# The last image of a deformable-attention kernel: score steps in another order, and the last tile attended in two parts

## What was changed

It has four pieces. The score steps of the last image go in another order, held in `STEPS`: early steps of heads 0 and 1, then the late steps of heads 0 and 1, and only then the early steps of head 2, its late steps, and the same of head 3. Two steps, not 18, stand ahead of the last attend. The early steps of heads 2 and 3 move into units 1 and 3 of the attention. The last attend works on three groups as soon as their 24 transfers are there, and then on the fourth, with every operation done twice on narrower tiles. On DVE, the experts of image 2 move behind the attend of tile 5. The row of maxima of the next head is put in front of the last block of the first unit (was: second block of the second unit), and ACT copies it at block 1 (was: 4).

```diff
+ORDER = ((1, 0), (1, 1), (0, 0), (0, 1), (1, 2), (0, 2), (1, 3), (0, 3))
+STEPS = [(early, h, i) for early, h in ORDER for i in range(EARLY_STEPS if early else LATE_STEPS)]
+STEP_OF = {step: n for n, step in enumerate(STEPS)}
...
-                ).then_inc(gathered[h], 16)
+                ).then_inc(gathered[h][j >= FIRST], 16)
...
-                    if row is not None and m == 4:
+                    if row is not None and m == 1:
                         keep_row(c, row)
...
+            NEXT_SCORES = [[(0, h + 1, i) for i in steps] for h in range(NH - 1)
+                           for steps in [(0, 1), (2,), (3,), (4,), (5,), (6,)] + [()] * 10]
+            for h in range(NH - 2):
+                for m, steps in ((3, (0, 1)), (4, (2, 3)), (5, (4, 5)), (6, (6, 7)), (7, (8,))):
+                    NEXT_SCORES[h * 2 * T + T + m] = [(1, h + 2, i) for i in steps]
...
-                        if not apart and h < NH - 1 and (hf, m) == (1, 1):
+                        if not apart and h < NH - 1 and (hf, m) == (0, T - 1):
                             maxima_row(c, h + 1)
...
+            def attend_last():
+                t, h, S = TILES - 1, (TILES - 1) % 2, (TILES - 1) * (S2 - 1)
+                finish_sum(3, T - 1)
+                ...
+                for part, (g0, g1) in enumerate(((0, G - 1), (G - 1, G))):
+                    ...
+                    await_group(3, t, part)
+                    ch.link(V.tensor_tensor(terms..., keys, qdesk[:, g0:g1]..., ALU.mult))
+                    ch.link(V.tensor_reduce(kd[:, js, :]..., terms, AX.X, ALU.add))
+                    ...
+                    dve.wait_ge(s["exp_ready"], t + part + 1)
+                    ...
+                    ch.link(V.tensor_tensor(terms, vals, wdesk[:, js, :]..., ALU.mult))
+                    ch.link(V.tensor_reduce(otok[:, T - 1, :]...[:, g0:g1], terms..., AX.X, ALU.add))
...
-                heads(2, 3, 1)
+                for h in range(NH):
+                    maxima(2, h)
+                    attend(3, 1 + h)
+                routed = route(2)
                 attend(3, 5)
+                experts(2, *routed)
                 finish_sum(3, 6)
...
-                late_maxima(0, 18)
-                attend(3, 7)
+                late_maxima(0, 2)
+                attend_last()
...
             def tail():
-                A = NH * EARLY_STEPS
+                A = STEP_OF[0, 0, 0]
...
-                for h in range(1, NH):
-                    late_maxima(A + h * LATE_STEPS, A + (h + 1) * LATE_STEPS)
-                    late_row(h)
+                for early, h in ORDER[ORDER.index((0, 0)) + 1:]:
+                    first = STEP_OF[early, h, 0]
+                    late_maxima(first, first + (EARLY_STEPS if early else LATE_STEPS))
+                    if not early:
+                        late_row(h)
```

More of the change, by code:

```diff
@@ L48 @@
 EARLY_STEPS, LATE_STEPS = T - 2 + (T - 2) // 2, 4 + (T - 2) // 2
+FIRST = (G - 1) * K2
 FETCHED = tuple(j for j in range(GK) if j not in WHOLE)
 STACKS = 2 * NH
+ORDER = ((1, 0), (1, 1), (0, 0), (0, 1), (1, 2), (0, 2), (1, 3), (0, 3))
+STEPS = [(early, h, i) for early, h in ORDER for i in range(EARLY_STEPS if early else LATE_STEPS)]
+STEP_OF = {step: n for n, step in enumerate(STEPS)}
 PACK = [
@@ L281, in build @@
         rowi_ready sel_loaded sel_ready positions_ready steps1 act_mark pe_mark dve_mark slot_ready pool_start
-        gathered0 gathered1 shifted exp_ready steps2 stage2_done o_transposed oT_ready proj_ready x1_ready sums1
+        first_gathered0 first_gathered1 last_gathered0 last_gathered1 shifted exp_ready steps2 stage2_done o_transposed oT_ready proj_ready x1_ready sums1
         var1_ready std1_ready tn_ready tn_transposed tT_ready q_done k_done v_done parts1 parts2 parts3
@@ L291, in build @@
         s = {n: sem(n) for n in names}
-        gathered = [s["gathered0"], s["gathered1"]]
+        gathered = [(s["first_gathered%d" % h], s["last_gathered%d" % h]) for h in range(2)]
         entries_written = [s["entries_written0"], s["entries_written1"]]
@@ L503, in softmax_exp, with last_softmax_exp @@
                 act.activation(ex[:, :], sc[:, :], ACT.Exp).then_inc(s["exp_ready"], 1)
+            def last_softmax_exp():
+                for part, js in enumerate((slice(0, FIRST), slice(FIRST, GK))):
+                    act.wait_ge(s["shifted"], TILES + part)
+                    act.activation(ex[:, js], sc[:, js], ACT.Exp).then_inc(s["exp_ready"], 1)
             def layer_norm(c, sums, var, std):
@@ L715, in turn3 @@
                 late_stacks(0)
-                sampling(31)
+                last_softmax_exp()
             def tail():
@@ L1062, in late_score @@
             def late_score(n):
-                early = n < NH * EARLY_STEPS
-                h, i = divmod(n, EARLY_STEPS) if early else divmod(n - NH * EARLY_STEPS, LATE_STEPS)
-                if n in (0, NH * EARLY_STEPS):
+                early, h, i = STEPS[n]
+                rows = len([1 for before, _, _ in STEPS[:n] if not before]) // LATE_STEPS
+                if n in (0, STEP_OF[0, 0, 0]):
                     hold(pe, s["stack_kept"], 3 * (STACKS - 1) + (NH if early else NH + 1), s["pe_mark"])
                     hold(pe, s["kstack_kept"], 3 + (NH if early else NH + 1), s["pe_mark"])
-                if not early and i == 0 and h:
-                    hold(pe, s["row_kept"], 3 * NH + h + 1, s["pe_mark"])
+                if i == 0 and rows:
+                    hold(pe, s["row_kept"], 3 * NH + rows + 1, s["pe_mark"])
                 if n >= 2:
@@ L1107, in late_image @@
                     late_stack(0, h)
-                late_scores(0, 20)
+                late_scores(0, 4)
                 late_project(1)
-                late_scores(20, 21)
+                late_scores(4, 5)
                 late_output(1)
-                late_scores(21, 27)
+                late_scores(5, 12)
                 late_turn(1)
-                late_scores(27, 29)
+                late_scores(12, 14)
                 late_queries(1)
-                late_scores(29, 33)
+                late_scores(14, 18)
                 late_parts(1)
@@ L1119, in late_image @@
                 late_stack(1, 1)
-                late_scores(33, A + 3)
+                late_scores(A, A + 3)
                 late_stack(1, 2)
@@ L1127, in late_image @@
                 hold(pe, s["kstack_kept"], 3 + 2 * NH, s["pe_mark"])
-            NEXT_SCORES = [(0, 1), (2,), (3,), (4,), (5,), (6,)] + [()] * 10
+            NEXT_SCORES = [[(0, h + 1, i) for i in steps] for h in range(NH - 1)
[3 more added lines that the diff above has]
+                    NEXT_SCORES[h * 2 * T + T + m] = [(1, h + 2, i) for i in steps]
             def attention(c, tb=None, apart=True):
@@ L1175, in attention @@
                         if not apart and h < NH - 1:
-                            for i in NEXT_SCORES[hf * T + m]:
-                                late_score(NH * EARLY_STEPS + (h + 1) * LATE_STEPS + i)
+                            for step in NEXT_SCORES[u * T + m]:
+                                late_score(STEP_OF[step])
                         hold(pe, s["probs_ready"], c * (UNITS * T) + u * T + m + 1, s["pe_mark"])
@@ L1418, in finish_sum, with await_group @@
                 dve.wait_ge(s["steps2"], (b * T + tile) * (S2 - 1))
+            def await_group(b, t, last_group):
+                n = G - 1 if not last_group else 1
+                pair, first = t // 2 + 1, T // 2
+                count = pair * n * K2 if b == 0 else first * n * K2 + (pair - first) * n * (K2 - 1)
+                dve.wait_ge(gathered[t % 2][last_group], 16 * count)
+            def attend_last():
+                t, h, S = TILES - 1, (TILES - 1) % 2, (TILES - 1) * (S2 - 1)
+                finish_sum(3, T - 1)
+                ch = Chain(dve, s["steps2"], S)
+                ch.link(V.tensor_copy(qdesk, qtok[:, t:t + 1, :].rearrange("p o (g c) -> p (o g) c", g=G)))
+                dve.wait_ge(entry_loaded[h], (t // 2 - T // 2) * 16 + 16)
+                for part, (g0, g1) in enumerate(((0, G - 1), (G - 1, G))):
+                    ng, js = g1 - g0, slice(g0 * K2, g1 * K2)
+                    nb = nbr[:, h, js, :].rearrange("p j (k n) -> p (j k) n", k=4)
+                    keys = nb[:, :, 0:HC].rearrange("p (g j) c -> p g j c", g=ng)
+                    vals = nb[:, :, HC:2 * HC]
+                    terms = prod.rearrange("p (j c) -> p j c", c=HC)[:, g0 * 4 * K2:g1 * 4 * K2]
+                    cwt = cw[:, t, js, :]
+                    mt = msk[:, t:t + 1, :].to_broadcast([P, ng, K2])
+                    by_g = lambda a: a[:, js].rearrange("p (g j) -> p g j", g=ng)
+                    top, total = small[:, 192 + g0:192 + g1], small[:, 196 + g0:196 + g1]
+                    await_group(3, t, part)
+                    ch.link(V.tensor_tensor(terms.rearrange("p (g j) c -> p g j c", g=ng), keys,
```

(43 more changed lines are left out.)

## The computation

```python
# stage 1: deformable neighbourhood attention, G=4 groups, K2=9 taps each
off  = conv1x1(pconv(q_img, pconv_off_w[i]), w_off[i], b_off[i])
k, v = deform_sample(kv[0, :, i], off, mask, ...), deform_sample(kv[1, :, i], off, mask, ...)
attn = softmax(einsum('bgnc,bgckn->bgnk', q * SCALE, k_all))     # over the 9 taps of a group
x    = x + einsum('bgnk,bgckn->bgnc', attn, v_all) @ w_proj + b_proj
# stage 2: full attention, 4 heads of 16, 1024 tokens of an image
att  = softmax(q @ k.T * scale);  t = t + (att @ v) @ W_proj + b_proj
# stage 3: 8 experts, the top 2 by the router
p, i = top_k(softmax(ln(t) @ router_w + router_b), 2)
t    = t + sum over the two of p * (ln(t) @ expert_w[i] + expert_b[i])
```

## The kernel as it stood

| what | value |
|---|---|
| median of three runs | 1606.58 us (1602.32 to 1607.02) |
| profiled execution, its own time | 1601.91 us |
| span of its trace | 1600.1 us |
| busy: PE, DVE, ACT, POOL | 69%, 55%, 28%, 65% |
| experts of image 2 on DVE (L1578 to L1583) | 1368.27 to 1381.30 us |
| attend of tile 5 of the last image (L1433 to L1409) | 1381.67 to 1392.77 us |
| last attend (L1433 to L1465) | 1448.88 to 1463.77 us |
| first block of unit 0 (L1181) | 1494.06 us |
| granted clock of PE, 1490 to 1508 us and 1508 to 1524 us | 0.50 and 0.92 of full |

### Its profile

The page is one execution under the profiler, slowest core; times in us unless marked ns, Lnnn a source line. Parts: engine busy times, 40 slices in busy tenths (PEclk is TensorE's granted clock), DMA queues, the critical chain, the costliest instruction groups (busy, mean ns, idle before and its releaser), DMA issues.

```text
span 1600.1 us, 14912 instructions
## 1 busy us (share of the span) xinstructions
PE 1108.7 (69%) x5214; PEld 542.4 (34%) x5229; DVE 874.5 (55%) x1351; ACT 452.6 (28%) x727; POOL 1037.8 (65%) x1080
## 2 busy tenths in 40 slices
PE   3877877867748557666657866877766667565887
PEld 1526444543334423222333321533432213241213
DVE  5325468256644547552755762566566553768415
ACT  2323312222113123223134323222143223031461
POOL 7077777777777777777777777746777777770000
PEclk9978887968868857878676887778787778585697
DMA  4113222322222312222211211212212211210000
GB/s 144 53 59 118 56 60 56 96 74 60 62 52 65 111 51 55 55 55 55 61 53 55 55 55 55 59 35 51 58 52 55 56 55 53 61 53 0 0 1 7
DMA packets 69891, 90.64 MB, mean 57 GB/s; under 512 B 46401, under 2 KB 47425, under 8 KB 69569
## 3 DMA queue, kind: packets, MB, share of 16 engines
q0 software_dynamic: 33792, 69.27, 15.8%
q1 hardware_dynamic: 10880, 17.31, 3.1%
q10 hardware_dynamic: 25152, 3.15, 1.3%
HBM read 76.56 MB, written 13.11 MB: 56 GB/s over the span
## 4 chain that ended last, share of the span: by engine, by line
POOL 46%; PE 19%; issue 17%; DVE 13%; ACT 3%; DMA 2%; POOLq 0%; SPq 0%; ACTq 0%; DVEq 0%
POOL arena L373 46%; PE desk L772 2%; PE PA L891 2%; PE PB L1140 2%; PE PC L1181 1%; PE PB L905 1%; DVE arena L1460 1%; DVE arena L1439 1%; DVE arena L1442 1%; PE PD L879 1%; PE PA L1085 1%; DVE arena L1582 1%; ACT arena L571 1%; PE PE L879 1%; DVE arena L1403 1%
## 5 line engine op out<-in xcount | busy, mean ns | idle before, releaser
L373 POOL DMA_INDIRECT arena<-neighbourhoods,arena x1056 | 1007.9, 954 | 394.5 <-issue 366.6
L772 PE MATMUL desk<-arena,const 128*128 128x256 f32 x558 | 163.6, 426 | 75.6 <-DVE arena L1460 68.6
L1181 PE MATMUL PC<-arena 99*128 99x512 bf16 x256 | 115.0, 502 | 107.0 <-ACT arena L571 89.9
L571 ACT ACTIVATE arena<-PC 128x512 f32<-128x512 f32 x256 | 142.1, 597 | 106.9 <-PE PC L1181 105.9
L1521 DVE TENSOR_REDUCE pmax<-PA 128x1 f32<-128x512 f32 x192 | 124.8, 690 | 76.8 <-PE PA L990 76.8
L772 PEld LDWEIGHTS desk<-arena,const 128*128 128x128 f32 x558 | 118.9, 218 | 106.0 <-issue 86.2
L1439 DVE TENSOR_TENSOR arena<-arena,desk 128x2304 f32<-128x2304 f32 x32 | 81.7, 2554 | 111.2 <-DMA arena<-neighbourhoods,arena 109.4
L1403 DVE TENSOR_TENSOR arena<-PA,arena 128x1024 f32<-128x1024 f32 x48 | 58.8, 1225 | 113.1 <-PE PC L891 103.2
L1181 PEld LDWEIGHTS PC<-arena 99*128 99x128 bf16 x256 | 22.7, 102 | 243.6 <-issue 242.3
L891 PE MATMUL PA<-arena 32*128 32x512 f32 x192 | 65.2, 759 | 44.0 <-DVE arena L1403 38.0
L1140 PE MATMUL PB<-arena 128*32 128x512 f32 x512 | 89.1, 782 | 6.7 <-ACT ov L557 6.2
(11 more groups left out here) (311 smaller groups left out, 1660.7 us busy)
## 6 DMA issues: line engine op xcount, KB each, us to landing
arena<-neighbourhoods,arena POOLq DMA_INDIRECT x1056
neighbourhoods<-arena SPq DMA_DIRECT2D x8, 1280.0 KB, 5.4
arena<-taps_in SPq DMA_DIRECT2D x1, 2768.0 KB, 11.8
whole_entries<-arena ACTq DMA_DIRECT2D x12, 128.0 KB, 2.5
arena<-whole_entries ACTq DMA_DIRECT2D x24, 64.0 KB, 2.5
const<-consts_in SPq DMA_DIRECT2D x1, 1084.0 KB, 9.5
y_out<-arena SPq DMA_DIRECT2D x4, 256.0 KB, 2.6
arena<-select_in SPq DMA_DIRECT2D x1, 768.0 KB, 13.2
```

Of the source, the lines that this page charges most:

```text
L373: pool.indirect_dma_start(out=nbr[:, h, j, :], out_offset=None, in_=tables[b], in_offset=bass.IndirectOffsetOnAxis(ap=slot[:, h, j:j + 1], ...
L571: act.activation(PT[:, (u * T + m) % RING, :], t_bank[m % 2], ACT.Exp).then_inc(s["probs_ready"], 1)
L772: last = pe.matmul(sdesk, cst("ident"), prod.rearrange("p (g j c) -> p g j c", g=G, j=K2)[:, :, k, :], start=(k == 0), stop=(k == K2 - 1))
L1181: pe.matmul(t_bank[m % 2], ks[0:KS + 3, k:k + P], qs[0:KS + 3, q:q + 512], start=True, stop=True)\
```

## A guess before measuring

DVE, not the gather, was taken to pace the last image and set the last attend's end. Unit 0 starting 14 us earlier, less 8.6 given back, made some 5.5 us: 1601.0 us, range 1594 to 1607.

## Measured

Run time went down by 0.63%.

The changed kernel takes 1595.76 us (median of 8 runs, 1593.01 to 1598.79) where the kernel before takes 1606.60 us (8 runs). The ratio is 0.9937 with a 95% interval from 0.9916 to 0.9959: 10.8 us, or 0.63%, faster.

A forecast was written before the change was run, and what follows sets the result against it.

The forecast's parts named there:

- one term of the wrong sign: Row of maxima in front of the first unit's last block: forecast as 2 us lost, PE waiting for DVE.
- DVE, not the gather, holds the last attend: Last image's last attend: DVE reduces two score steps ahead, not 18, so about 11.2 us go; DVE still sets its end.
- Experts of image 2 behind the attend of tile 5, 4.4 us: On DVE, value sums it waited 6.6 us for run beside the experts' last 4.3 us: about 4.4 us go.
- The divided attend costs 3 us of small operations, and the gather does not hold it: Last attend: small operations done twice, about 3 us more; the three groups should be there when DVE comes.
- 1 to 2 us less between the last attend and the first row of maxima: Up to the first row: 16 early steps instead of 18, three no longer filling the stacks' wait; 1 to 2 us go.
- 18 steps in the units cost 6.6 us, 3.3 for each nine: Units 1 and 3: nine early steps in five blocks take 7.6 us against 4.3 without; 3.3 us more each, 6.6 together.
- The price of 0.85 us a step: Units 1 and 3: a step with two banks takes about 0.85 us between PE and DVE, so nine take 7.6 us.
- The row of maxima ahead of the first unit's last block costs 2 us, as PE waits for VectorE: Attention units: PE waits for DVE about 0.7 us for each of three heads, 2 us lost.
- The clock, 1 or 2 us either way: Attention units: the clock, 0.50 until 1508, may rise earlier or later against the units, 1 or 2 us either way.

## Afterwards

### Why the prediction was right in direction and off in size

The changed kernel is 10.8 us faster; 5.5 was predicted. The main cause of the outcome is the order of the score steps: 16 reductions leave the stretch in front of the last attend, on the last tile, which ends the gather phase, and the eight attention units behind it, which take 18 steps instead, lose less than that (5.2 to 5.5 us). With the old order put back alone the kernel took 1606.55 us beside 1610.64 for the kernel before, so 0.36 of the 0.63% go with it, give or take 0.25, and 4.8 of 11.0 us by the traces. The measured time, 1595.8 us, lies in the predicted range of 1594 to 1607 us near its lower end; the range was wide enough for a sum with one term of the wrong sign.

- **DVE, not the gather, holds the last attend: right.** The 16 reductions that leave were priced at 11.2 us. From the value sums of tile 5 to the last attend the two traces differ by 11.1 us.
- **Experts of image 2 behind the attend of tile 5, 4.4 us: right.** DVE's wait for the value sums fell from 6.63 to 2.93 us, 3.7 us. With the experts put back alone the trace was 3.4 us longer; the timed runs have 3.1 us, which is within their noise.
- **The divided attend costs 3 us of small operations, and the gather does not hold it: right.** It grew from 15.4 to 18.3 us, with no wait between its parts. Undivided it waited 5.70 us for its transfers and took 2.7 us more in the trace; the 2.4 us of the timed runs are within their noise.
- **1 to 2 us less between the last attend and the first row of maxima (the negated row maxima that the first unit needs): wrong, but small.** It took 0.3 us more. The traces show why two fewer steps did not help. Three steps now stand between the two operations on DVE that split the last part (L1682 and L1687), where one stood, and the first key stack is copied on DVE 18.4 us after the attend, not 16.1. The steps left behind the copy then take 2.0 us less.
- **18 steps in the units cost 6.6 us, 3.3 for each nine: right in kind, somewhat too large.** Left out, they made the units 5.2 us shorter, and with the old order 5.5. Both parts of the price were off. The price of 0.85 us a step came from rows at PE's half clock; at the full clock six reductions stood 0.63 us apart, and nine steps took 6.5 us, not 7.6. But without steps the same stretch of blocks took 2.9 us, not 4.3 (the late steps started 7.2 us after the row of maxima instead of 10.9, and the early ones start at 4.3). So a nine at the full clock cost 3.6 us, more than predicted, and the total came out smaller through head 2, whose nine cost 1.6 us in traces whose clocks differ. In the chain of waits a transposed score block of 512 columns took 0.22 us at the full clock, and a score matmul of 512 columns 0.43 us at the half clock. The Trainium skill, "TensorE: Matmul & The Clock Gate", section "Back-to-back issue gap", has a gap of N / 1.2 and N / 2.4 + 2.5 ns between matmuls of N columns, which is 427 and 216 ns; the trace agrees with both.
- **The row of maxima ahead of the first unit's last block costs 2 us, as PE waits for VectorE: this is the step that failed.** The wait is there, as PE's timeline of the changed kernel shows for the three heads (L1007 are the row matmuls):

```profile
1492.69 0.62 PE L1007 MATMUL PA<-ident,nmz 128*99 128x128 bf16 x8 [0.61 <-DVEq L1722]
...
1510.00 0.62 PE L1007 MATMUL PA<-ident,nmz 128*99 128x128 bf16 x8 [0.33 <-DVEq L1722]
...
1528.06 0.62 PE L1007 MATMUL PA<-ident,nmz 128*99 128x128 bf16 x8 [0.34 <-DVEq L1722]
```

But the sum had only the new wait and not the stall that the old place had. There the row matmuls stood behind value products with ScalarE idle (1.06 us in unit 3, 2.72 us in unit 1 at the half clock), and ScalarE's 1.02 us copy came on top. With the new place alone in the kernel before, the units shrank by 4.3 us and the kernel by 0.15% (0.9971 to 1.0 of before). Of the 4.3 us, 2.1 were won at the full clock and are the place; the clock may have a share in the other 2.2. With the old place alone in the changed kernel it was 4.7 us slower, give or take 4; the units' trace has 3.7 us, of which 1.2 us fell in the two heads at the full clock. So a term that was put at 2 us lost was worth 2.1 to 4.3 us won in the units of the kernel before, and it paid for a good part of the 18 steps.
- **The clock, 1 or 2 us either way: of that order, not separated.** It rose 8 us after the first row of maxima in the changed kernel, 20 us after it in the kernel before and 14 us after it in that kernel with the new place of the row. The 2.2 us that the first head gained by the new place hold this.

By the traces the terms are 11.1 and 3.7 won up to the last attend, 2.9 and 0.3 lost up to the first row, 5.5 lost for the steps and 4.3 won by the place of the row with its share of the clock, and 0.6 won in the rest, which gives 11.0. Predicted were 11.2 and 4.4 won, 3 lost, 1 to 2 won, 6.6 lost and 2 lost.

### What to carry to other kernels

Where an operation is moved in a queue that several engines share in turns, price the stall of the old place along with the wait of the new one: both stand in the timeline of the kernel before, the first as idle time of the engine that is fed. Put work that one engine has to do for another (here ScalarE's copy) beside a stretch that does not need it (here PE's value products). Splitting an operation on its input pays only once the operation starts before the input is whole (here 3.3 us before the last issue, where it started 10 us after it in the kernel before), so check it again after anything ahead of it has been shortened.

### What the runs showed of the hardware that was not expected

A shorter attention was followed by a slower stretch behind it. In the three traces whose eight units took 65.6 to 65.9 us the granted clock fell to 0.50 some 3 us after the last fold (the last matmuls of the units), for 3.4 to 6.8 us. In the other five, the kernel before among them (units of 69.9 to 74.8 us), it stayed at 1.00 there, and the rest took 39.5 to 40.2 us instead of 40.7 to 42.3. The chain of waits shows the price for the kernel before and for the same kernel with only the row of maxima in its new place, in that order:

```profile
1563.65 1.46 PE PE L765 x6
1565.11 0.10 issue
1565.21 0.64 PE PC L1205 x4
```

```profile
1567.12 2.77 PE PE L765 x6
1569.88 1.71 PE PC L1205 x8
```

The same six matmuls (L765) take 2.77 us instead of 1.46. The runs do not show what PE's activity has to do with it: the three dips came after units in which PE was busy for 55 of 66 us, and the runs without one had 58 of 70 to 62 of 75. So against the kernel before, of some 4 us won in a stretch that PE paces, 0.6 to 2.2 were lost behind it, and a term of this size cannot be read from one stretch alone.
